# An offset-sampled convolution and a per-image convolution on one Trainium2 core: tiles of the small products, and the engine that reads out the first convolution

**Trace summary.** How to read it: one execution, slowest core, us unless ns; L and a number is a source line. 1 busy time by engine, 2 the same in 40 slices (tenths; PEclk the granted TensorE clock), 3 DMA queues, 4 the chain that set the end, 5 groups by cost and what they waited for, 6 DMA issues and landing times.

```text
span 1515.1 us, 28782 instructions
## 1 busy us (share of the span) xinstructions
PE 1455.5 (96%) x11468; PEld 625.1 (41%) x11468; DVE 1358.7 (90%) x1268; ACT 1049.6 (69%) x1586; POOL 376.1 (25%) x359
## 2 busy tenths in 40 slices
PE   5879888999999999999999999999999999999998
PEld 2323334444444444444444444444444444444443
DVE  4999999999998999999998999989999899999930
ACT  6767567676787767776777767777678775656533
POOL 5000603216131330505122070411503133050010
PEclk9989999999999999999999999999999999999999
DMA  7456455675777668675778667776677665756468
GB/s 264 140 181 189 122 174 181 198 232 169 249 220 229 191 195 252 208 230 167 220 224 253 181 201 216 226 217 210 185 233 227 222 197 176 219 162 205 138 180 264
DMA packets 226869, 308.60 MB, mean 204 GB/s; under 512 B 17200, under 2 KB 169136, under 8 KB 226736
## 3 DMA queue, kind: packets, MB, share of 16 engines
q1 hardware_dynamic: 225184, 305.22, 65.6%
q0 software_dynamic: 1552, 1.55, 0.4%
HBM read 190.28 MB, written 38.14 MB: 151 GB/s over the span
## 4 chain that ended last, share of the span: by engine, by line
PE 80%; DVE 16%; issue 1%; DMA 1%; ACT 1%; POOL 0%; SPq 0%; DVEq 0%; ACTq 0%; POOLq 0%
PE z L409 40%; PE dc L449 22%; PE dw L482 14%; DVE nb L800 3%; PE z L482 3%; DVE nb L820 2%; DVE nb L822 2%; DVE nb L817 2%; DVE xv L807 1%; DVE nb L826 1%; DVE nb L824 1%; DVE yr L844 1%; DVE nb L808 1%; PE sm L532 1%; DMA yr<-in_planes 1%
## 5 line engine op out<-in xcount | busy, mean ns | idle before, releaser
L409 PE MATMUL z<-xv,wos 128*64 128x384 f32 x4608 | 762.2, 487 | 6.8 <-DMA xv<-in_x 6.8
L409 PEld LDWEIGHTS z<-xv,wos 128*64 128x64 f32 x4608 | 327.3, 136 | 425.2 <-issue 417.6
L449 PE MATMUL dc<-sr,wds 128*32 128x384 f32 x2304 | 403.9, 496 | 30.9 <-DVE yr L844 29.9
L449 PE MATMUL dc<-sh,wds 128*32 128x384 f32 x2304 | 403.5, 496 | 0.0
L800 DVE COPY_PREDICATED nb<-mu,xv 128x2280 f32<-128x2280 uint16 x96 | 268.8, 2800 | 13.9 <-ACT mu L622 13.8
L615 ACT ACTIVATE du<-z,ob 128x768 f32<-128x768 f32 x96 | 86.5, 901 | 232.5 <-PE z L409 229.4
L449 PEld LDWEIGHTS dc<-sr,wds 128*32 128x32 f32 x2304 | 136.1, 110 | 259.6 <-issue 258.9
L482 PE MATMUL dw<-yr,wy 128*64 128x388 f32 x616 | 229.6, 494 | 0.0
L482 PE MATMUL dw<-yh,wy 128*64 128x388 f32 x616 | 229.6, 494 | 0.0
L636 ACT ACTIVATE nb<-xv 128x2292 f32<-128x2292 f32 x96 | 202.6, 2111 | 11.0 <-DVE sr L833 9.7
L615 ACT ACTIVATE dv<-z,ob 128x768 f32<-128x768 f32 x96 | 86.4, 900 | 125.0 <-PE z L409 125.0
(11 more groups left out here) (122 smaller groups left out, 1599.5 us busy)
## 6 DMA issues: line engine op xcount, KB each, us to landing
xv<-in_x SPq DMA_DIRECT2D x272, 384.0 KB, 4.6
yr<-in_xr SPq DMA_DIRECT2D x96, 392.0 KB, 6.5
out<-ot SPq DMA_DIRECT2D x96, 388.0 KB, 6.1
yh<-yr SPq DMA_DIRECT2D x178, 196.0 KB, 5.7
st<-in_planes SPq DMA_DIRECT2D x56, 576.0 KB, 7.8
sh<-sr SPq DMA_DIRECT2D x160, 194.0 KB, 2.8
sh<-sr SPq DMA_DIRECT2D x32, 145.5 KB, 2.5
yr<-in_planes SPq DMA_DIRECT2D x8, 576.0 KB, 10.0
```

The source lines that it names most:

```text
L409: last = nc.tensor.matmul(acc[m], weights[:, kx, :], view[:, :, kx:kx + W], start=kx == 0, stop=kx == 2)
L449: last = nc.tensor.matmul(dc[m, q, 0:NB * PAIRS], weights[:, kx, q], view[:, :, cols], start=first, stop=final)
```

**Old kernel.**

- Runs: median 1517.85 us of 3 (1517.3 to 1518.15)
- The profiled execution: 1516.9 us; its span 1515.1 us
- Busy: TensorE 1455.5 us (96%), VectorE 1358.7 (90%), ScalarE 1049.6 (69%), GpSimd 376.1 (25%)
- Transfers: 65.6% of 16 engines' span on SyncE's queue, 0.4% on GpSimd's

**Reference program.**

```python
x = x + _L0_conv_ref(_gn(x), w_off, b_off, w_dcn, b_dcn)
x = x + _L1_conv_ref(_gn(x), w1, b1, w2, b2)
```

**Modification.** The small products are cut into groups of 32 output columns (`quarters`). `evacuate` moves from VectorE to ScalarE, where it stands at the head of the next step and adds the bias only. The residual is no longer loaded beforehand by SyncE: after `evacuate` GpSimd issues a transfer that adds it to `yr` in place, and `y_square` waits for that transfer (`r_in`). Since the sums are now taken ahead of the residual, `y_norm` works with deviations from the image's input mean, and `hidden` gets a third product (`w1x`, `pooled_x`).

```diff
             def average(what, b, col, src):
                 small_turn(what, b)
-                nc.tensor.matmul(sm[:, col:col + src.shape[1]], kc[:, K_AVG], src, start=True, stop=True)\
-                    .then_inc(small, 1)
+                for m in quarters:
+                    last = nc.tensor.matmul(sm[m, col:col + src.shape[1]], kc[:, K_AVG][:, m], src, start=True, stop=True)
+                last.then_inc(small, 1)
...
             def hidden(b):
-                pe.wait_ge(y_step, Y_STEPS * b + 7)
+                pe.wait_ge(y_step, Y_STEPS * b + 8)
...
-                for q in range(Q):
-                    last = nc.tensor.matmul(sm[:, C_HID:C_HID + 1], w1r[:, q], pooled[:, q:q + 1],
-                                            start=q == 0, stop=q == Q - 1)
+                for m in quarters:
+                    for q in range(Q):
+                        nc.tensor.matmul(sm[m, C_HID:C_HID + 1], w1r[:, q, m], pooled[:, q:q + 1],
+                                         start=q == 0, stop=False)
+                    last = nc.tensor.matmul(sm[m, C_HID:C_HID + 1], w1xr[:, m], pooled_x[:], start=False, stop=True)
...
                 for t in range(TAPS // 2):
-                    last = nc.tensor.matmul(sm[:, C_TAP + t:C_TAP + TAPS:TAPS // 2], w2r[:, t, :], hid[:],
-                                            start=True, stop=True)
+                    for m in quarters:
+                        last = nc.tensor.matmul(sm[m, C_TAP + t:C_TAP + TAPS:TAPS // 2], w2r[:, t, m], hid[:],
+                                                start=True, stop=True)
...
@@ ScalarE
+            def evacuate(n):
+                b, j = divmod(n, CHUNKS)
+                k = y_at(n)
+                wait(act, dw_mm, Q * (n - YS + 1))
+                if n >= YS:
+                    act.wait_ge(y_sh[(n - YS) % HS], ring(n - YS, HS, h_dmas))
+                for q in range(Q):
+                    act.wait_ge(dcn_mm, Q * n + q + 1)
+                    nc.scalar.activation(yr[:, k:k + NB, q, 1:PAIRS + 1],
+                                         dc[:, q, 0:NB * PAIRS].rearrange("p (k w) -> p k w", w=PAIRS),
+                                         ACT.Identity, bias=db[b % 2][:, q:q + 1],
+                                         accum_out=ys1[b % 2][:, q, j:j + 1]).then_inc(y_done, 1)
+
             def y_square(n):
-                act.wait_ge(y_done, Q * (n + 1))
+                act.wait_ge(r_in[n % YS], ring(n, YS, r_dmas))
...
                 c, e = i - DW_STEP, i - DCN_STEP - 1
+                if e >= 0:
+                    evacuate(e)
                 if b + 1 < B and 1 < o <= STILES + 1:
                     x_sums(b + 1, o - 2)
...
+            evacuate(LAST - 3)
+            finish_both(TAIL)
             y_square(LAST - 3)
-            finish_both(TAIL)
+            evacuate(LAST - 2)
+            finish_both(TAIL + 1)
             y_square(LAST - 2)
-            finish_both(TAIL + 1)
             finish_both(TAIL + 2)
+            evacuate(LAST - 1)
+            evacuate(LAST)
             y_square(LAST - 1)
             y_square(LAST)
...
@@ VectorE
-            def evacuate(n):
...
-            for i in range(TOTAL - 1):
+            for i in range(TOTAL):
                 select(i)
                 blend(i)
-                if 0 <= i - DCN_STEP:
-                    evacuate(i - DCN_STEP)
...
@@ GpSimd
+            def add_residual(n):
+                b, j = divmod(n, CHUNKS)
+                k = y_at(n)
+                pool.wait_ge(y_done, Q * (n + 1))
+                pool.dma_start(yr[:, k:k + NB], xr[b, j], accum_op=ALU.add).then_inc(r_in[n % YS], 16)
...
             for i in range(TOTAL):
                 b, o = divmod(i, CHUNKS)
+                if i > DCN_STEP:
+                    add_residual(i - DCN_STEP - 1)
...
+            for n in range(LAST - DCN_STEP, TOTAL):
+                add_residual(n)
             set_y_edges(B - 2)
             y_norm(B - 1)
```

More of the change, by code:

```diff
@@ L88 @@
 EDGES = 4
+STAGED = -(-STILES * SW // (Q * PW))
 def y_rows(b):
@@ L182, in block_kernel @@
         pooled = sb("pooled", [P, Q])
+        pooled_x = sb("pooled_x", [P, 1])
+        xdev = [sb(f"xdev{s}", [P, 1]) for s in range(2)]
+        my = sb("my", [P, 1])
+        w1xr = sb("w1xr", [P, P])
         hid = sb("hid", [P, 2])
@@ L404, in _ @@
             halves = (slice(0, 2 * C), slice(2 * C, P))
+            quarters = [slice(C * g, C * g + C) for g in range(G)]
             def conv(acc, weights, whole, moved):
@@ L506, in x_biases @@
                 for i in range(2):
-                    for m in halves:
-                        nc.tensor.matmul(sm[m, C_OB + i:C_OB + i + 1], wo_sum[:, i], mean, start=True, stop=True)
+                    for g, m in enumerate(quarters):
+                        half = slice(C * (g % 2), C * (g % 2) + C)
+                        nc.tensor.matmul(sm[m, C_OB + i:C_OB + i + 1], wo_sum[:, i, half], mean, start=True, stop=True)
                 for q in range(Q):
-                    for g in range(G):
-                        last = nc.tensor.matmul(sm[C * g:C * g + C, C_DB + q:C_DB + q + 1], wd_sum[:, q], mean,
+                    for m in quarters:
+                        last = nc.tensor.matmul(sm[m, C_DB + q:C_DB + q + 1], wd_sum[:, q], mean,
                                                 start=True, stop=True)
@@ L540, in y_bias @@
                     for t in range(2):
-                        for m in halves:
-                            last = nc.tensor.matmul(sm[m, C_WB + q:C_WB + q + 1], wy[b % 2][:, q, t], my_neg[:],
+                        for g, m in enumerate(quarters):
+                            half = slice(C * (g % 2), C * (g % 2) + C)
+                            last = nc.tensor.matmul(sm[m, C_WB + q:C_WB + q + 1], wy[b % 2][:, q, t, half], my_neg[:],
                                                     start=t == 0, stop=t == 1)
                 last.then_inc(small, 1)
-            pe.wait_ge(cleared, 3)
+            pe.wait_ge(cleared, 5)
             pe.wait_ge(first_in[STILES - 3], 16)
@@ L746, in _ @@
                     wait(act, o_done, Q * CHUNKS * (b - 1))
-                    read("wb", b - 1, wb[:], sm[:, C_WB:C_WB + Q], bias=mvy[:, 0:1])
+                    read("wb", b - 1, wb[:], sm[:, C_WB:C_WB + Q], bias=my[:])
                     act.wait_ge(small_rd, SMALL["wb", b - 1] + 1)
@@ L785, in _ @@
             act.wait_ge(o_done, Q * CHUNKS * (B - 1))
-            read("wb", B - 1, wb[:], sm[:, C_WB:C_WB + Q], bias=mvy[:, 0:1])
+            read("wb", B - 1, wb[:], sm[:, C_WB:C_WB + Q], bias=my[:])
             act.wait_ge(small_rd, SMALL["wb", B - 1] + 1)
@@ L833, in blend @@
                 nc.vector.tensor_tensor(by_parity, side, own, ALU.add).then_inc(sampled, 1)
-            def evacuate(n):
-                b, j = divmod(n, CHUNKS)
-                k = y_at(n)
-                dve.wait_ge(r_in[n % YS], ring(n, YS, r_dmas))
-                if j == 0:
-                    dve.wait_ge(small_rd, SMALL["ob", b] + 1)
-                for q in range(Q):
-                    y = yr[:, k:k + NB, q, 1:PAIRS + 1]
-                    dve.wait_ge(dcn_mm, Q * n + q + 1)
-                    nc.vector.scalar_tensor_tensor(
-                        out=y, in0=dc[:, q, 0:NB * PAIRS].rearrange("p (k w) -> p k w", w=PAIRS),
-                        scalar=db[b % 2][:, q:q + 1], in1=y, op0=ALU.add, op1=ALU.add,
-                        accum_out=ys1[b % 2][:, q, j:j + 1]).then_inc(y_done, 1)
-            dve.wait_ge(cleared, 3)
+            dve.wait_ge(cleared, 5)
             dve.wait_ge(piv, 1)
@@ L872, in _ @@
             nc.vector.tensor_scalar(wos[0][:], wo[:], rx[:], None, ALU.mult).then_inc(wo_ok, 1)
-            for i in range(TOTAL - 1):
+            for i in range(TOTAL):
                 select(i)
                 blend(i)
-                if 0 <= i - DCN_STEP:
-                    evacuate(i - DCN_STEP)
-            select(LAST)
-            evacuate(LAST - 3)
-            blend(LAST)
-            for n in range(LAST - 2, TOTAL):
-                evacuate(n)
         @block.gpsimd
@@ L971, in y_norm @@
                 ts(pooled[:], pooled[:], ry[:], None, ALU.mult).then_inc(y_step, 1)
-                ts(my_neg[:], mvy[:, 0:1], -1.0, None, ALU.mult)
+                ts(pooled_x[:], xdev[b % 2][:], ry[:], float(Q), ALU.mult, ALU.mult).then_inc(y_step, 1)
+                ts(my_neg[:], my[:], -1.0, None, ALU.mult)
             def set_y_pads(b):
@@ L1044, in _ @@
                 if i == 0:
-                    for t, a in ((w1r, w1), (b1c, b1), (w2r, w2), (b2r, b2)):
+                    for t, a in ((w1r, w1), (w1xr, w1x), (b1c, b1), (w2r, w2), (b2r, b2)):
                         pool.dma_start(t[:], a).then_inc(loaded_late, 16)
```

41 lines of the change are left out of this document (17 added, 24 removed).

**Outcome.** Faster: a run takes 1.6% less time than it did.

The changed kernel takes 1492.99 us (median of 4 runs, 1491.56 to 1494.68) beside 1517.82 us for the kernel before on the same chip: a ratio of 0.9837, 95% interval 0.982 to 0.9854. The profiled execution took 1494.68 us, its span 1492.9, that is 22.2 us less than the span of 1515.1 before. The sum that the prediction made came within 2 us of it, but its three terms did not, as the stretches show.

A forecast was written before the change was run, and what follows sets the result against it. VectorE was taken to bound the steps before `depthwise`, TensorE those from 294 to 1430 us. 1516.9 - 21.5 - 7 + 4.5 = 1492.9 for the profiled execution; the runs' median lies 0.95 above: 1494 us, range 1484 to 1513.

The forecast's parts named there:

- its three terms: First 19 steps -21.5 us, small products in the steps behind them -7 us, tail +4.5 us.
- The first 19 steps: Before `depthwise` starts: VectorE without L844 has shorter steps, 13.27 us instead of 14.44; -21.5 us (-16.4 to -29.9).
- low end: First 19 steps: L800 of step 17 starts 16.4 us earlier, TensorE keeping its distance behind VectorE.
- The sign of 267 to 277 us for step 19: End of the first stretch: the offsets of step 19 would start at 267 to 277 us.
- The small products: Per-image products on 32 columns: -1.1 us per image, six times behind step 19; -7 us (-9 to -2).
- The price of 14.4 ns: Small products: each 32-column instruction takes 14.4 ns, so the 64 of `taps` take 0.92 us instead of 2.02.
- The tail: After the last `deform`: evacuation, issue, landing, square and totals follow one another; +4.5 us (+3 to +13).
- ScalarE and the landing in the middle: Steady part: two evacuations per step fit ScalarE's idle time and a 6.5 us landing fits its cycle; cost 0.
- The slow adding transfer: Rival: from about 10 us of landing ScalarE's cycle exceeds TensorE's step; at 11 us about 1635 us; chance 0.12.
- The descriptors did not wait for VectorE: Rival: GpSimd's transfer issues are held by VectorE's operations; 1502 us, or about 1650 in the long form, chance 0.04.
- ScalarE was not the bound: Rival: evacuations of 1.4 us add 0.5 us to 8 of 12 steps, 25 us in all, 1519 us; chance 0.08.

The follow-up runs named there:

- two more traces: Changed kernel with the adding transfer issued later (1577.57 us), and with the residual of chunks 93 to 95 loaded by SyncE and added by VectorE (1484.59 us).
- the tail experiment: Changed kernel with the residual of chunks 93 to 95 loaded early by SyncE and added by VectorE instead of the adding transfer: 1484.59 us, ratio 0.9786.
- the run of the small products alone: Kernel before with only the small products cut to 32 columns, VectorE still evacuating and SyncE loading the residual: 1499.37 us, ratio 0.9887.

**Why the prediction was right, and where it was not.**

The time was forecast at 1494 us and came at 1493, and the direction and the mechanism hold: VectorE's steps in the first stretch went to 13.3 us (12 of them from 84.18 to 244.09), L844 gone, and plain steps stayed at 14.54. But that the sum is so close is luck: a term that was too hopeful was made good by one that was too cautious: -6.7 us of expected gain missed, 8.8 us more of it elsewhere, 3.9 us more of loss.

**The first 19 steps: -21.5 predicted, -14.8 measured (-16.0 and -17.2 in two more traces), at the low end of -16.4 to -29.9.** The low end was worked out from VectorE's step, and that part held: VectorE's step 17 started at 258.24 where 256.7 was worked out, and at 256.41 in the trace that has step 19 at 276.20. The sign of 267 to 277 us for step 19 was met in that trace alone. What failed is "I take some 5 us beyond the low end", the belief that TensorE would follow VectorE more closely. It follows 20.4 us behind (19.8 in that other trace), as before (20.3). The sentence that "small products of image 0 stand in TensorE's order and wait for ScalarE's squares and GpSimd's arithmetic" named the right place and gave it no price. It was 5.18 us of wait and 2.6 us of slower offsets behind it. Taking that wait away returned 2.0 to 4.4 us and no more, since the residual's landing, the weights and the first shifts for `depthwise` then end last, a few us earlier. The 8.73 us wait, longer and five steps before, cost nothing.

**The small products: -7 predicted, -15.8 measured, outside -9 to -2.** The price of 14.4 ns came from sixteen instructions in 0.23 us, counted up to the first product of another shape. TensorE's timeline at the start of the changed kernel has these sixteen behind sixteen more of their shape:

```profile
23.69 0.30 PE L503 MATMUL sm<-mr,wo_sum 128*32 128x1 f32 x16 [1.21 <-POOL mr L903]
23.83 0.28 PE L506 MATMUL sm<-mr,wd_sum 128*32 128x1 f32 x16
24.05 6.35 PE L402 MATMUL z<-xv,wos 128*64 128x384 f32 x38
```

The first sixteen take 0.14 us, 8.8 ns each, and the second 0.22: what is more there lies at the end of the run, before the first product of another shape, and a long run has it once. The 64 instructions of `taps` take 0.59 us beyond a plain step (15.13 - 14.54), 9.2 ns each, the 8 of an average 0.04 us. `hidden` was priced at +0.4 for running in one group at a time; its 24 instructions take 0.39 us beyond a plain step, 0.15 less than before, and 0.15 us when neighbours go to different groups. So that price (0.9 us) was too high by half, though the loop does keep to one group. `y_bias`, held at nothing, gave 0.21. Per image that is -2.65 instead of -1.1. The Trainium skill (TensorEngine Tiling (Array Packing), Instruction Overhead) gives each matmul an overhead of some 60 cycles, by an estimate 25 ns for each of these. The trace's 9.2 ns does not agree with that for products that go to four groups in turn.

**The tail: +4.5 predicted, +8.4 measured, inside +3 to +13.** Landing (5.2 us) and square were right. Missed: the last `deform` was to end 0.9 us sooner, and the last evacuation came 1.2 us later relative to step 95. TensorE stood 2.24 us before `deform` of chunk 94, and the last neighbour shifts landed 4.5 to 4.9 us after their issue where they had taken 2.7 and 2.2, while the adding transfer has 41.5% of the DMA engines (1421 to 1427). Without that transfer the wait goes, as the tail experiment shows, though it does not separate the shared engines from other causes. After the totals, 1.6 us more went (48.9 us to the end, 47.3 before). The first `depthwise` there takes 5.31 us instead of 2.76, at the lower clock behind 5.5 us of idle TensorE; but the kernel without transfers in the tail, with a granted clock of 1.00, takes 48.4 us there too, so it is not shown that the clock made the 1.6.

**ScalarE and the landing in the middle: cost 0, right.** Evacuations of 570 ns, ScalarE still waiting for TensorE before 136 tanhs in the middle (63 and 73), landings with a median of 5.0 (6.5 taken) and no square waiting between 320 and 1399 us. An issue was taken as 0.56 us and takes 0.90.

**The rivals.** The slow adding transfer did not come, but its price was too small. It counted on one cycle of ScalarE and so on 15.7 us for every step at a landing of 11 us (1635); at 13 us the kernel took 1846, with steps of very different length, for which no experiment gives the cause; and with a delay of 4.6 us, where that sum gave nothing, it took 1577, because whatever stands behind the issue in GpSimd's order is held as well. The descriptors did not wait for VectorE: an issue takes 0.87 us in the tail beside an idle VectorE and 0.90 on the mean of all. ScalarE was not the bound.

**What to carry to other kernels.**

A wait in the list has a price only if the engine that sets the pace reaches it: 8.73 us of TensorE's idling were free and 5.18 us five steps later were not, and the pacing engine's own start times told them apart at once. Price a wait by what is late next, not by its length. An accumulating transfer is a good place for an addition in a stretch where its landing has room (5.0 us here, and no square waits in the middle), as long as the engine that issues it need not wait for something late; where the pipeline runs empty, load early and add on an engine that has nothing left to do, which gave 7.2 us of the tail here (8.4 in the runs' medians). Small per-image products are cheap to cut into 32-column groups, and the order of the groups is worth a try.

**What the runs showed of the hardware.**

- Products of one or two moving columns in 32-column groups, the groups in turn, take 9.2 ns each in a run of 64, and 6 to 7 ns for the 24 of `hidden` when the groups alternate (0.15 us), against 16 ns when its six instructions per group follow each other (0.39 us). The order alone does not set that price: with four instructions per group in the same order, in the run of the small products alone, 16 took 0.13 us, 8 ns each.
- GpSimd's eight operations of `y_norm` on one or two columns take 11.5 us beside a busy VectorE and 2.4 us beside an idle one (1445.09 to 1447.52 in the tail):

```profile
1446.96 0.32 POOL L968 TENSOR_SCALAR pooled<-pooled,ry 128x2 f32<-128x2 f32 x1
1447.25 0.27 POOL L969 TENSOR_SCALAR pooled_x<-xdev,ry 128x1 f32<-128x1 f32 x1
```

  The same two take 2.65 and 1.92 us in step 16, and each ends just after an instruction of VectorE: at 246.98 and 248.88, while L818 of 244.09 (2.74 us, shown above) ends at 246.83 and this one at 248.86:

```profile
247.85 1.01 DVE L826 COPY_PREDICATED nb<-mv,nb 128x768 f32<-128x768 uint16 x1
```

  The Trainium skill (SBUF — State Buffer, Who interferes with whom) says that a VectorE instruction with two SBUF inputs contends with a GpSimd instruction that reads SBUF, and not with one that only writes it. The trace agrees for these operations, beside which VectorE runs COPY_PREDICATED and TENSOR_TENSOR alone. The issues of transfers do not grow: 0.87 us in the tail and 0.90 on the mean of all.
- A transfer from GpSimd's queue that adds to its destination lands 1.2 us later than one that overwrites it (392 KB, 5.0 against 3.8 us) and takes 0.32 us more to issue.
- After TensorE idled 5.2 us the offsets took 10.38 us, after 8.7 us 10.68, instead of 7.74; after 2.5 us 9.52. The granted clock is 0.50 (1.2 GHz) from 249 to 254, from 168 to 172 and from 95 to 97.5 us, within these three.
